# A latent-attention and MoE layer on one core: tasks on normalised rows placed two steps later, the first experts' inputs four

## The edit

The diff, whole:

```diff
@@ -167,11 +167,13 @@
         b = FIRST[GROUPS * (s + 1)] + 3
         for q in range(QT):
             out.append((b + q, "y_turn", QT * s + q))
-        out += [(b + 4, "norm_ln", ("attn", s)), (b + 5, "norm_out", ("attn", s)), (b + 6, "x1_turn", s), (b + 7, "logits", s)]
+        out += [(b + 4, "norm_ln", ("attn", s)), (b + 5, "norm_out", ("attn", s))]
+        b += 2 * (s < SUPERS - 1)
+        out += [(b + 6, "x1_turn", s), (b + 7, "logits", s)]
     for g in range(MOE_GROUPS):
-        b = FIRST[2 * GROUPS * (g + 1)] + 3 + 8
+        b = FIRST[2 * GROUPS * (g + 1)] + 3 + 8 + 2 * (g < MOE_GROUPS - 1)
         out += [(b, "top2", g), (b + 1, "count", g), (b + 1, "slots", g)]
-        b += 9 if g < MOE_GROUPS - 1 else 2
+        b += 13 if g < MOE_GROUPS - 1 else 2
         if g < MOE_GROUPS - 1:
             out += [(b, "in_turn", (g, 0)), (b + 1, "in_turn", (g, 1))]
             b += 1
```

## The computation

```python
x = L0_attn_x
x = layernorm(x + attn(x, W_dq, W_uq, W_dkv, W_uk, W_uv, W_o))
x = layernorm(x + ffn(x, w_router, wi, wo))

# attn: causal softmax of q_lat . c_kv / sqrt(8), per head
# ffn, for each of 2 groups of 1024 tokens:
router_probs = softmax(x @ w_router)
gate, idx = top_k(router_probs, 2)
pos = place of each (choice, token) in its expert, by a running count; places past 80 are dropped
expert_in = gather(x, by expert and place)
h = relu(einsum('egch,ehf->egcf', expert_in, wi))
expert_out = einsum('egcf,efh->egch', h, wo)
y = sum over the two choices of gate * expert_out
```

## Where the time went without the edit

| | |
|---|---|
| median of 3 runs | 597.27 us |
| the profiled execution | 596.03 us, of which its span 594.3 us |
| TensorE busy | 526.7 us (89% of the span) |
| VectorE busy | 447.7 us (75%) |
| ScalarE busy | 347.2 us (58%) |
| GpSimd busy | 63.1 us (11%) |
| mean granted clock of TensorE | 0.953 of 2.4 GHz |

### Its profile

How to read it: one execution, slowest core, us unless ns; L and a number is a source line. 1 busy time by engine, 2 the same in 40 slices (tenths; PEclk the granted TensorE clock), 3 DMA queues, 4 the chain that set the end, 5 groups by cost and what they waited for, 6 DMA issues and landing times.

```text
span 594.3 us, 10315 instructions
## 1 busy us (share of the span) xinstructions
PE 526.7 (89%) x3491; PEld 217.0 (37%) x3491; DVE 447.7 (75%) x1311; ACT 347.2 (58%) x711; POOL 63.1 (11%) x64
## 2 busy tenths in 40 slices
PE   4967999889999998989989999989999999946990
PEld 2523333333333333224445333333233332232890
DVE  3786999898888988866757878978879852448516
ACT  0614556656667765755755767667777779920230
POOL 9400000000000000540000550000000000000040
PEclk9966999999999999998999999999999999976996
DMA  3489893200000300110000260000000000000024
GB/s 86 124 216 206 209 274 81 43 2 2 2 2 1 82 2 2 36 59 1 2 12 1 44 42 0 2 2 1 1 2 2 1 2 10 28 1 1 11 35 49
DMA packets 25410, 24.90 MB, mean 42 GB/s; under 512 B 2314, under 2 KB 22668, under 8 KB 25356
## 3 DMA queue, kind: packets, MB, share of 16 engines
q1 hardware_dynamic: 21660, 20.42, 14.0%
q0 software_dynamic: 1280, 2.62, 3.7%
q10 hardware_dynamic: 2416, 1.18, 0.7%
HBM read 16.81 MB, written 7.28 MB: 41 GB/s over the span
## 4 chain that ended last, share of the span: by engine, by line
PE 57%; issue 20%; DVE 13%; DMA 3%; POOL 3%; ACT 2%; SPq 0%; ACTq 0%; DVEq 0%; POOLq 0%
PE acc L1078 16%; PE ring L1039 15%; PE ring L1061 14%; POOL exp_in L565 2%; DVE part_max L768 2%; DVE unused L773 2%; PE ring L1065 2%; DMA qT<-maxT 1%; PE ms L1169 1%; PE ms L1163 1%; DVE kT L928 1%; PE ring L1169 1%; PE ring L1163 1%; DVE stats L802 1%; DMA wo<-in_L_attn_W_dkv 1%
## 5 line engine op out<-in xcount | busy, mean ns | idle before, releaser
L648 ACT ACTIVATE probs<-ring 128x512 f32<-128x512 f32 (+3 forms) x560 | 268.4, 537 | 137.9 <-PE ring L1065 74.8
L768 DVE TENSOR_REDUCE part_max<-ring 128x1 f32<-128x512 f32 x384 | 254.3, 685 | 46.8 <-PE ring L1039 44.0
L1039 PE MATMUL ring<-kT,qT 126*128 126x512 bf16 (+3 forms) x640 | 221.9, 361 | 10.3 <-DVE part_max L773 4.5
L1061 PE MATMUL ring<-qT,kT 128*128 128x512 bf16 (+3 forms) x640 | 214.7, 352 | 3.8 <-DMA qT<-maxT 3.5
L1078 PE MATMUL acc<-probs,v 128*9 128x512 f32 (+3 forms) x1280 | 147.7, 534 | 0.9 <-ACT yT L659 0.9
L773 DVE CUSTOM_DVE_ANT_0 unused<-ring,causal 128x128 bf16<-128x128 f32 (+3 forms) x256 | 120.1, 483 | 21.8 <-PE ring L1039 19.6
L1039 PEld LDWEIGHTS ring<-kT,qT 126*128 126x128 bf16 x640 | 62.0, 98 | 178.5 <-DVE part_max L768 102.3
L1061 PEld LDWEIGHTS ring<-qT,kT 128*128 128x128 bf16 x640 | 61.9, 99 | 47.2 <-ACT probs L646 15.7
L1065 PE MATMUL ring<-later,ident 128*128 128x128 bf16 x256 | 55.4, 221 | 0.0
L1078 PEld LDWEIGHTS acc<-probs,v 128*9 128x9 f32 x1280 | 19.0, 88 | 50.6 <-issue 25.9
L646 ACT ACTIVATE probs<-ring 128x1024 f32<-128x1024 f32 (+3 forms) x40 | 33.2, 898 | 3.1 <-issue 1.8
(11 more groups left out here) (174 smaller groups left out, 340.3 us busy)
## 6 DMA issues: line engine op xcount, KB each, us to landing
kT<-parts_k SPq DMA_DIRECT2D x9, 384.0 KB
qT<-parts_q SPq DMA_DIRECT2D x9, 384.0 KB
wi<-in_L_ffn_wi SPq DMA_DIRECT2D x1, 2048.0 KB, 18.7
parts_k<-wi SPq DMA_DIRECT2D x3, 384.0 KB, 4.0
parts_q<-wi SPq DMA_DIRECT2D x3, 384.0 KB, 4.8
kT<-parts_k SPq DMA_DIRECT2D x12, 96.0 KB
qT<-parts_q SPq DMA_DIRECT2D x12, 96.0 KB
x<-in_L_attn_x ACTq DMA_DIRECT2D x4, 256.0 KB, 4.1
```

The source lines that it names most:

```text
L648: nc.scalar.activation(probs[:, at, 0:width], ring[:, bank, 0:width], ACT.Exp).then_inc(exp_done, 1)
L768: nc.vector.tensor_reduce(dst, sc[i % SRING][:, :], AX.X, ALU.max).then_inc(sc_used, 1)
L1039: nc.tensor.matmul(sc[i % SRING][:, 0:w], qT[s % 2][0:MROW, head, qt * P:(qt + 1) * P], kT[0:MROW, head, c * QUERIES:c * QUERIES + w], sta ...
L1061: ins = nc.tensor.matmul(bank[:, 0:QUERIES - off], kT[:, head, j * P:(j + 1) * P], qT[s % 2][:, head, off:QUERIES], start=True, stop=True, ...
```

## On the chip

Run time went down by 0.52%.

The changed kernel took 591.99 us (median of 11 runs, 590.33 to 593.92), the kernel before beside it 594.32 us (11 runs): a ratio of 0.9948, 95% interval 0.9923 to 0.9972. That is 0.5% faster: 3.1 us by the ratio (1.7 to 4.6), 2.3 us between the medians, where 4.7 us were forecast. The profiled execution took 593.54 us, 2.49 less than the one of before.

What follows compares the result with a forecast made beforehand. TensorE was taken as the bound between 60 and 480 us. The terms -5.5 - 1.2 + 0.4 + 0.0 + 1.6 = -4.7 us, counted from the 597.27 us median, gave 592.6 us, with a range of 589.0 to 595.5.

Steps and rivals of the forecast that it cites:

- (a): Group 0's `in_turn`: its 2.86 us wait for the DMA and the low clock behind it go, 5.5 us gained.
- 2.86 alone: Lower bound of (a), in us: only the wait of `in_turn` is gained, if the clock falls elsewhere instead.
- (b): `x1_turn` of super 1: its 1.55 us stall goes, VectorE takes some back, 1.2 us gained.
- (c): `x1_turn` of super 0: 1.59 us stall goes, 1.60 behind `max_turn` 6 and 0.4 at it come, +0.4 us.
- (d): `x1_turn` of super 2: old stalls go, new ones at and behind `max_turn` 13 come, sum 0.0 us.
- a single fall at a new stall: Rival: the clock falls once elsewhere, costing 2.65 us, 595.3 us; chance 0.10.
- (e): Step 91: `expert_o` (0, 7) now follows `max_turn` 12, a new TensorE wait of +1.6 us.
- (f): Other queues: GpSimd's later gather keeps 8 us of cover ahead of super 2's sum, no cost.
- new stalls don't come: Rival: ScalarE frees the bank at once in (c), (d), (e); gain 10.9 us, 586.4 us; chance 0.09.
- `in_turn` still waits: Rival: the DMA lands too late, the whole gain of (a) is missing, 598.1 us; chance 0.02.
- VectorE takes the gain: Rival: around the three normalisations TensorE's gained time returns as ring waits, 597.7 us; chance 0.09.
- falls at all three new stalls: Rival: the clock falls in steps 27, 91 and 107, each 2.65 us, 600.6 us; chance 0.04.

Runs made afterwards that it cites:

- in70: Kernel before with only `in_turn` and the first group's experts' tasks moved, two steps later; ratio 0.9921 to the kernel before.
- plus3: Changed kernel with `x1_turn` and `logits` of supers 0 and 2 three steps later than before instead of two; 589.04 us, ratio 0.9894 to the kernel before.
- after_2: The changed kernel profiled once more, unchanged; no run time is given, `keep_y` 11 to 12 gave -0.26 us in place of +1.34.
- before_2: The kernel before profiled once more, unchanged; no run time is given, the wait of `in_turn` was 3.01 us with the clock at 1.00.
- in74: Kernel before with only `in_turn` and the first group's experts' tasks moved, six steps later; ratio 0.9965 to the kernel before.
- best: plus3 with the other three pairs behind a `max_turn` also taken apart; 582.73 us, ratio 0.9788 to the kernel before.
- pause_4: Kernel before with ten added TensorE stalls in super 3, each of four GpSimd fills; stalls 1.45 to 1.72 us, no run time given.
- only_s1: Changed kernel without its moves of `x1_turn` and `logits` in supers 0 and 2; ratio 0.9928 to the kernel before.

## Looking back

### Why the forecast held, and where it was off

**(a), `in_turn`.** The mechanism was right. The wait is gone and the slack came out as worked out: SyncE issues the load at 269.00, its median time to landing is 2.9 us, and `in_turn`, six steps later than before (the four of the title count from `slots`), asks for it at 278.4, over 6 us after that. The size was right for the profiled execution (in70: -5.82 us against 5.5) and too large for the mean, as far as the counts of falls tell; in70's own time, 3.0 to 6.4 us, leaves it open. The step that was off is "and with it the reason for the fall of the clock": the fall was priced well (2.65 us, measured 2.8) but counted whole, where a stall of about this length brought one in 7 of 10 added stalls and, behind `in_turn` itself, in 4 of 5 profiles. At 0.7 the part is worth 2.86 + 0.7 x 2.8 = 4.8 us, an estimate. The bound "2.86 alone" stood there, but for a fall elsewhere, not for none.

**(b), super 1.** Forecast -1.2, measured -1.84 or -1.85 us in every profile that has the move. VectorE took little back: the largest new ring waits in this stretch are 0.23 us at 241.04 and 0.15 at 233.05. What the sum left out is the wait at the score banks behind `slots`, 1.23 us before and 0.21 us after, where it comes two steps later:

```profile
241.82 0.39 PE L1039 MATMUL ring<-kT,qT 126*128 126x512 bf16 x1 [1.23 <-DVE part_max L768]
```

```profile
247.84 0.39 PE L1041 MATMUL ring<-kT,qT 126*128 126x512 bf16 x1 [0.21 <-DVE part_max L770]
```

The 1.55 and the 1.0 us are together 0.7 more than what came; the two new ring waits are 0.4 of it, the rest is open. Why the wait shrank was not tried by itself.

**(c), super 0.** Forecast +0.4, measured +1.45 us. The new stall was right (1.59 us against 1.60), the wait at `max_turn` 6 wasn't there (140.34, no idle; the prediction's own times, 138.5 and 138.7, give 0.2 us and not the 0.4 taken), and the term left out was the one of (b): TensorE, no longer held at step 25, ran on and stood 1.02 us at the score banks while VectorE was in the normalisation (L843, 133.76 to 134.87 us). The other 0.4 us have no wait of their own. The prediction named that mechanism for super 1, where it hardly came, and not for super 0, where it did. plus3 keeps the 1.02 us wait and loses the rest.

**(d), super 2.** Forecast 0.0, measured -0.26 us without a fall (after_2) and +1.34 with one (the profile after). In: 1.40 us behind `max_turn` and 0.30 at it, where 1.60 and 0.6 had been taken. The rival of a single fall at a new stall is what the profiled execution showed. But the old stall of 1.92 us could do the same (before_2, one of eight profiles that have it), so that in the mean less may be lost than the first two profiles say; two profiles of the new stall, one with a fall, don't tell how often it comes.

**(e), step 91.** The stall came as forecast, 1.40 us against 1.6; the four steps that bring the pair cost 1.92 us between in70 and in74, and the pairs of steps 79 and 91 taken apart together gave 3.15 (best against plus3), some 1.6 each.

**(f).** GpSimd's cover ahead of the sum of super 2 shrank from 27.50 us to 9.95 us, against 8 worked out, and no later step waits for it.

```profile
375.28 1.26 POOL L591 TENSOR_TENSOR res<-res,x 128x512 f32<-128x512 f32 x1 [9.95 <-DVEq L823]
```

With (a) at 4.8, (e) at 1.9, (b) and (c) as measured and (d) between -0.3 and +1.3 the mean comes to between 2.0 and 3.6 us; 3.1 (1.7 to 4.6) was measured. This sum is put together after the fact. That the time forecast, 592.6 us, came within 0.6 us of the measured one is luck in part. As a ratio the forecast is 0.9921, just outside the interval of 0.9923 to 0.9972: the gain was forecast too large. The absolute time was helped by its base: the three runs behind 597.27 us lie in the upper part of what before does (594.32 us over 11 runs), so that the ratio, not the time, is what the sum is to be held against. The rivals "new stalls don't come" and "`in_turn` still waits" fell, "VectorE takes the gain" held for super 0 alone (its waits at `max_turn` 6 and 13 were 0 and 0.30 us), the single fall elsewhere was there in the first profile and not in the second, and falls at all three new stalls were not seen together.

On the rule cited ahead, the Trainium skill (TensorE: Matmul & The Clock Gate, "What's actually happening"), that the monitor's window runs freely and isn't reset by the kernel: the runs agree. The same kernel gave a fall in one execution and none in the next at the same stall (2.86 and 3.01 us; 1.40 us twice), and stalls of one length within one execution did both. The two stalls that the prediction compared, 2.86 and 1.92 us, differ in length and could not tell this. Nothing here shows the window itself: any cause that changes from one execution to the next would fit.

### What to carry to other kernels

When a task is moved to a later step, look up what else stands in that step on the same buffer: here one step more, behind `max_turn`'s step and not in it, turned +1.45 us into -0.19, and +1.34 with a fall of the clock (-0.26 without) into -1.86. The three pairs left then, two of which had been there all along, were worth 5.8 us in the profile, more than the change. A stall in a trace has a price near its length, and one that is a matter of chance, the clock behind it: count the second by how often it comes, over several executions, before counting it whole. Compare two kernels by the distances between the same points of their traces; where these agree to 0.01 us outside the edit, a gain of 1 us is plain that 11 runs each leave open.

### What the runs showed of the hardware

A fall of TensorE's clock from 2.4 to 1.2 GHz followed none of ten stalls of 1.45 to 1.72 us, five of ten of 2.03 to 2.31 us and seven of ten of 2.62 to 2.89 us, in otherwise dense work, and a stall of 3.01 us could pass without one. The fall of step 107 came at a shorter stall, of 1.40 us, but behind a wait of 0.30 us and four short transposes (0.38 us). A low stretch was not always of one length: behind `in_turn` it reached from 265.3 to 272.1 us in the first profile of before, and in pause_4, behind a wait of 2.74 us, from 267.8 to 271.2 us, with the four transposes of `in_turn` still at full speed (0.63 us). Also the first 60 us, which no edit touched, differed by up to 1.8 us between the profiles (`keep_y` 0 at 68.87 us in before, at +0.40 in after, +1.82 in only_s1), which is as much as most of the terms argued about here. The last part varies too: from `keep_y` 15 to the end of the span before takes 71.3 us and in70 75.9 us, with the same instructions, a clock of 0.50 from 570 us on, 52 us after `keep_y` 15 where before has 1.00 for 60 us, and so 4.6 us of a single profile that say nothing of its edit.
